# Attention and mixture-of-experts kernel: VectorE stages the experts' weights in place of GpSimd

## The diff under test

The two copies of each tile and the register loads move from GpSimd's stream to VectorE's. VectorE loads the experts of eight tiles at once, at every eighth step, and keeps them in eight registers. In step i it then stages tile i-1 and, behind that, does the two hidden steps of tile i-2. GpSimd has nothing to do in this stage. VectorE's waits for the late weights and for the last row constants stand behind its plan, which ends eight steps later than the point at which GpSimd began.

```diff
-            def stage(i, q):
-
-                if since(i, 2):
-
-                    pool.wait_ge(s_gu, i - 1)
-                pool.sem_inc(s_held["pool"], 1)
-                e = pool.value_load(tile_expert[0:1, bass.ds(i, 1)], min_val=0, max_val=E - 1)
-                for k in range(DC):
-                    nc.gpsimd.tensor_copy(staged[:, q, k, :], Wgu_sb[k][:, bass.ds(e, 1), :]).then_inc(s_staged, 1)
-
-            pool.wait_ge(s_plan, TILES_PLANNED)
-            pool.wait_ge(s_late, LATE_LOADS * 16)
-            pool.wait_ge(s_rowc, B * 2)
-            for i in range(RING):
-                stage(i, i % 2)
-            with pool.Fori(1, MT // RING) as p:
-                for r in range(RING):
-                    stage(p * RING + r, r % 2)
...
+            chosen_expert = {}
+
             def estep(i, r):
+                if r % RING == 0:
+
+                    for m in range(RING):
+                        if live(i + m, 1, MT):
+                            chosen_expert[m] = dve.value_load(tile_expert[0:1, bass.ds(i + (m - 1), 1)], min_val=0, max_val=E - 1)
+                if live(i, 1, MT):
+
+                    if since(i, 3):
+
+                        dve.wait_ge(s_gu, i - 2)
+                    dve.sem_inc(s_held["dve"], 1)
+                    for k in range(DC):
+                        nc.vector.tensor_copy(staged[:, (r - 1) % 2, k, :],
+                                              Wgu_sb[k][:, bass.ds(chosen_expert[r % RING], 1), :]).then_inc(s_staged, 1)
                 if live(i, 2, MT):
                     q = r % 2
                     g, u = guP[q][:, 0:P], guP[q][:, P:2 * P]
...
+            dve.wait_ge(s_rowc, 2 * B)
+            dve.wait_ge(s_late, LATE_LOADS * 16)
             ewalk(dve, estep)
```

## The program it belongs to

```python
x = x + xattn(layernorm(x), ctx_1024, top_k=32, ...)      # x: (16, 512, 256), ctx_1024: (16, 1601, 256)
# feed-forward, xf = layernorm(x) as (T, d)
shared = silu(xf @ Sg) * (xf @ Su) @ Sd
probs = softmax(xf @ Wr)
topk_p, topk_i = top_k(probs, K)                           # K = 2 of E = 16
cw = zeros((T, n_exp)).at[arange(T)[:, None], topk_i].add(topk_p)
def step(acc, ew):
    wg, wu, wd, c = ew                                     # (256, 128), (256, 128), (128, 256)
    y = silu(xf @ wg) * (xf @ wu) @ wd
    return acc + y * c[:, None]
x = x + routed + shared
```

## Baseline

| | |
|---|---|
| time, median of 3 runs | 1559.56 us (1558.65 to 1560.6) |
| the profiled execution | 1556.32 us, its span 1554.6 us |
| PE busy | 1461.0 us, 94% |
| DVE busy | 1230.0 us, 79% |
| ACT busy | 877.1 us, 56% |
| POOL busy | 820.6 us, 53% |
| 1157 to 1372 us (expert tiles), 215 us: busy | PE 210.95, DVE 76.97, ACT 126.36, POOL 99.68 us |
| granted clock there | 1.00 |

### Its profile

How to read it: one execution, slowest core, us unless ns; L and a number is a source line. 1 busy time by engine, 2 the same in 40 slices (tenths; PEclk the granted TensorE clock), 3 DMA queues, 4 the chain that set the end, 5 groups by cost and what they waited for, 6 DMA issues and landing times.

```text
span 1554.6 us, 31658 instructions
## 1 busy us (share of the span) xinstructions
PE 1461.0 (94%) x8853; PEld 1166.8 (75%) x8854; DVE 1230.0 (79%) x1927; ACT 877.1 (56%) x1815; POOL 820.6 (53%) x1189
## 2 busy tenths in 40 slices
PE   6799999999999999999999999997569999999997
PEld 4477778787787787878878777877459999965554
DVE  1899999999999999999999999999243333337777
ACT  3466766667667676666766767654235555531110
POOL 3143445556555565555655555553654444457776
PEclk9899999999999999999999999999779999999999
DMA  5001102111131111202113020120565555536665
GB/s 187 1 1 43 52 19 97 42 57 62 38 98 39 60 56 43 97 17 82 55 43 98 14 84 35 50 85 19 184 199 174 165 163 163 165 124 197 207 198 166
DMA packets 116211, 142.96 MB, mean 92 GB/s; under 512 B 10807, under 2 KB 103790, under 8 KB 116078
## 3 DMA queue, kind: packets, MB, share of 16 engines
q1 hardware_dynamic: 81838, 87.86, 18.2%
q0 software_dynamic: 12352, 33.59, 6.7%
q10 hardware_dynamic: 21888, 19.93, 3.8%
HBM read 86.81 MB, written 54.53 MB: 91 GB/s over the span
## 4 chain that ended last, share of the span: by engine, by line
PE 46%; issue 24%; DVE 12%; POOL 11%; POOLq 3%; ACT 2%; DMA 1%; DVEq 1%; SPq 0%; ACTq 0%
PE scoreP L1262 16%; PE pvP L1352 12%; POOL work L719 7%; PE turnP L1262 5%; DVE work L1097 4%; PE outP L1262 3%; PE turnP L1305 3%; POOLq L696 3%; DVE work L1108 3%; PE turnP L1346 3%; POOL xn L698 2%; DVE best L1103 2%; DVE work L1065 1%; POOL expert_in L617 1%; PE turnP L1312 1%
## 5 line engine op out<-in xcount | busy, mean ns | idle before, releaser
L1352 PE MATMUL pvP<-probT,mem 128*128 128x128 f32 (+1 forms) x3328 | 427.6, 277 | 0.2 <-ACT probT L857 0.2
L1352 PEld LDWEIGHTS pvP<-probT,mem 128*128 128x128 f32 (+1 forms) x3328 | 405.0, 193 | 5.2 <-issue 1.6
L1103 DVE MAX8 best<-work 128x8 f32<-128x1601 f32 x192 | 350.1, 1824 | 14.2 <-DVE work L1097 5.2
L1262 PE MATMUL scoreP<-memT,qT 128*128 128x512 f32 (+1 forms) x1024 | 356.0, 500 | 1.7 <-ACT work L832 1.7
L626 POOL TENSOR_TENSOR work<-work 128x1024 f32<-128x1024 f32 (+1 forms) x128 | 220.4, 1743 | 240.7 <-ACT work L868 239.0
L1262 PEld LDWEIGHTS scoreP<-memT,qT 128*128 128x128 f32 x1024 | 188.6, 189 | 146.6 <-issue 123.1
L1108 DVE MATCH_REPLACE8 work<-best,work 128x1601 f32<-128x1601 f32 x128 | 231.9, 1812 | 0.8 <-issue 0.7
L857 ACT ACTIVATE probT<-turnP 128x512 f32<-128x512 f32 (+1 forms) x256 | 124.9, 515 | 107.7 <-PE turnP L1346 107.6
L1262 PEld LDWEIGHTS scoreP<-qT,xn 128*128 128x128 f32 x1152 | 152.0, 193 | 13.4 <-DVE xnT L1187 5.6
L1184 DVE SCALAR_TENSOR_TENSOR xnT<-xnT,scoreP 128x128 f32<-128x128 f32 x144 | 41.5, 288 | 149.2 <-ACT xnT L932 147.3
L1262 PE MATMUL scoreP<-qT,xn 128*128 128x128 f32 x1152 | 153.8, 277 | 3.9 <-POOL xn L698 3.2
(11 more groups left out here) (172 smaller groups left out, 2164.9 us busy)
## 6 DMA issues: line engine op xcount, KB each, us to landing
mem<-in_ctx_dram SPq DMA_DIRECT2D x16, 1536.0 KB
mem<-expert_in SPq DMA_DIRECT2D x144, 128.0 KB, 2.0
expert_out<-work ACTq DMA_DIRECT2D x144, 128.0 KB, 1.7
res<-in_x_dram SPq DMA_DIRECT2D x16, 512.0 KB, 4.3
kept<-xn2T SPq DMA_DIRECT2D x16, 512.0 KB, 3.0
memT<-kept SPq DMA_DIRECT2D x16, 512.0 KB, 3.7
out_dram<-res SPq DMA_DIRECT2D x15, 512.0 KB, 3.3
expert_in<-xn,slot_i POOLq DMA_INDIRECT x128, 2.4
```

The lines of the kernel that those rows point to most:

```text
L1103: nc.vector.max(b8, rest[:, q, :]).then_inc(s_topk, 1)
L1262: mm = pe.matmul(to, lhsT, rhs, start=(n == 0), stop=(n == len(terms) - 1))
L1352: mm = pe.matmul(pvP[:, h * P:(h + 1) * P], mem[0:rows(c), mq, c, h * P:(h + 1) * P], probT[0:rows(c), c, :], start=(c == 0), stop=(c == S ...
```

## A guess before measuring

TensorE was taken to set the pace in the expert tiles, 1.54 us a tile; 17 stops of 4.1 us, 70 us, on top of the earlier time of about 1559 us gave 1630 us, 8 in 10 between 1602 and 1655.

## On the chip

The kernel now needs 8.0% more time.

| | |
|---|---|
| time before, median of 4 runs | 1559.94 us (1558.65 to 1560.6) |
| time after, median of 4 runs | 1681.81 us (1681.15 to 1682.33) |
| ratio after / before | 1.0796, 95% interval 1.0779 to 1.0814 |
| span of the profiled execution | 1554.6 us before, 1679.4 us after |

The kernel became 122 us slower. The expert stage, taken from the first gate/up product of the experts to the first of the shared expert, is 233.5 us long in the trace of before (1144.12 to 1377.65) and 362.7 us in that of after (1140.59 to 1503.33), 129 us more. The attention ended some 5 us earlier in the profiled execution of after: TensorE turns the experts' first tile at 1137.72 us against 1142.64. Nothing in it was changed, and in the other traces of this study that moment lies between 3.4 us before and 7.0 us behind that of before.

What follows compares the result with a forecast made beforehand.

Steps and rivals of the forecast that it cites:

- A faster copy is worth next to nothing: Expert tiles: GpSimd's staging lies beside TensorE's work and costs it almost nothing; no gain can exceed a few us.
- Seven tiles of eight cost nothing: VectorE in tiles without loads: two copies behind the hidden steps are done by about 1245.95, before gate/up at 1246.33.
- The loads don't overlap: VectorE's stream, every eighth tile: nothing shows register loads overlapping on one stream, so eight take 4.8 us.
- The rival forecast: Loads of a block overlap and fit into the slack; TensorE never waits, time stays at 1559 us; same 0.04.
- 0.60 us a load, 4.1 us a stop: Every eighth tile: eight loads on VectorE take 4.8 us, TensorE stands 4.1 us; 17 times, 70 us.
- The seven loads ahead of the first tile add at most 1 us: Start of the expert stage: these loads end near the first gate/up and add at most 1 us.
- The clock: TensorE behind the stops: if they lower the clock again, up to 20 us more, counted only in the range.

## Review

### Why the prediction was wrong

The prediction had 1630 us with 1602 to 1655 us; the kernel takes 1681.81 us, against 1559.94 before (ratio 1.0796, 1.0779 to 1.0814). The direction was right, and so was the mechanism of the stops; the clock behind them was left out. 70 us were forecast, 122 came.

**Main cause.** The eight register loads of a block run one after the other on VectorE's in-order stream, 0.71 us each, 5.65 us together, between the hidden steps of one tile and the weight copies of another. TensorE, which sets the pace at 1.54 us a tile, runs out of staged weights and is delayed by 5.1 us on average at each of 17 blocks, 87 us; behind each stop it works at a lower clock for two tiles, 42 us. With one load a tile in place of eight in a row, on the same engine and with the same copies, the kernel took 1553.12 us, ratio to before 0.9977 (0.996 to 0.9994): the whole loss was gone.

**"A faster copy is worth next to nothing": right.** VectorE copies 128x256 in 0.29 us, GpSimd took 0.40. With VectorE copying and no register loads at all (the experts' choice left out) the kernel took 1556.13 us, ratio 0.9993 (0.9976 to 1.0009). GpSimd's copies had been ready before TensorE needed them, but for 3.2 us in four waits over the whole stage.

**"Seven tiles of eight cost nothing": right.** Within a block TensorE's gate/up starts stay 1.54 us apart, and VectorE waits 0.50 us for each tanh.

**"The loads don't overlap": right.** In the trace each load's 0.30 us, its 0.19 us of register arithmetic and its range check are over before the next begins. The rival forecast, that a block costs about as much as one load, would have given 1559 us.

**"0.60 us a load, 4.1 us a stop": too small.** The 0.60 us were read on GpSimd from one load's start to the issue of the copy, without the arithmetic for the next address that comes ahead of each load; a row of loads on GpSimd runs at 0.67 us each (the second starts at 1234.87 us and the eighth at 1238.91 in the kernel that has GpSimd load in blocks of eight), on VectorE at 0.71. So the block is 5.65 us and not 4.8, and the stop 5.1 on average and not 4.1; 0.85 us of that difference are the loads themselves. This mis-sized term is worth 17 x 1.0 = 17 us. With it alone the forecast would have been some 1648 us, still inside its range.

**"The seven loads ahead of the first tile add at most 1 us": slightly too small.** TensorE waited 1.2 us for that tile's weights, and from its first turning to its first gate/up it took 2.87 us against 1.48 before, 1.4 us more.

**The clock: the step that failed.** The prediction saw that the first gate/up after a long idle stretch took 1.71 us instead of 1.05, but left this out of the sum and allowed it at most 20 us in the range. (The two figures are of two views: in the timeline the passes took 1.91 us against 1.05, in the chain of waits 1.71 against 0.89.) Two things were missed. That difference is of eight passes of one tile alone; everything TensorE does, for two tiles, was slower: 3.14 and 2.78 us from start to start instead of 1.54, 2.8 us in all at the block shown, of which only 0.2 us remained where the clock was held. And it came at every block: the granted clock was 0.83 from 1157 to 1372 us, where it had been 1.00, a mixture of the levels of 1.2 and 2.4 GHz. When TensorE was given 4.4 us of idle products within each stop, the clock stayed at 1.00 and the expert stage shrank from 362.7 to 320.8 us, though TensorE had more to do. So the clock's share is 41.9 us, a third of the stage's loss, and the stops' share is 320.8 - 233.5 = 87.3 us. Together 129.2 us; the span grew by 124.8, as the attention ahead of the stage ended some 5 us earlier in that execution.

The Trainium skill's page "TensorE: Matmul & The Clock Gate" describes under "HAM oscillation — how this bites in real kernels" a kernel whose waits let the clock fall at each tile, so that the cost of a cold start is paid every time instead of once. The traces agree: 17 stops, each with about two slow tiles, 41.9 us.

**Is it the engine or the block?** With staging left on GpSimd and only its loads put into blocks of eight, the kernel took 1638.98 us in one run, 81 us more than before, 76.4 us of them in the expert stage. The block is the cause. With the same 144 loads on VectorE in blocks of four it took 1680.53 us: a stop is 2.35 us on average instead of 5.1, but there are 35 instead of 17, and the clock's share stays near 40 us.

What remains open: why the kernel with one load a tile is 0.2% faster than before, as its expert stage is equally long (233.3 us against 233.5); and what decides behind which of the short stops the clock falls (with blocks of four, 26 of 35).

### What to carry to other kernels

A register load held its engine's stream for 0.7 us here, and loads in a row add up; what is hidden one at a time, in a gap that each round has anyway, becomes a stop when it is gathered into a block, and blocks of half the size didn't help either, since each was still longer than the time in hand. Ask not how much an engine does in a round but how long its stream is away from the work that another one waits for. And when TensorE is made to stop, price the stop twice: read from the trace how long all its work stays slow behind an idle stretch, and add that for every stop.

### What the runs showed of the hardware

- A load of a register from SBUF costs far more than the load itself. On VectorE the TENSOR_LOAD took 301 ns (median of 144), the whole step with address arithmetic and range check 0.71 us; on GpSimd it is 0.67 us in a row. The Trainium skill's page "DMA: Bandwidth & Descriptors", section "Latency and other measured facts", states a floor of about 600 ns for `tensor_load`; here the instruction alone is half of that, and the step with what belongs to it is above it; for such a row of loads the measured 0.71 us counts.
- Delays of 1.9 to 2.45 us were followed by a lower clock in only 26 of 35 cases. Idle times of 1.65 to 2.12 us (four of GpSimd's blocks of eight) were followed by passes of 1.15 us and no slow tile, and all 17 of 4.3 to 5.1 us by two slow tiles. Products of 4.4 us into an unused bank within each of those kept the clock at 1.00.
- Of two 128x256 float32 copies within SBUF the second starts 0.21 us behind the first on VectorE, though each is 0.29 us long in the trace; on GpSimd it starts 0.34 us behind, and each is 0.40 us long.
